# Loads asked for ahead, projections moved forward, and a transpose moved from TensorE to the DMA engines, in a two-layer transformer block

**Profile.** How to read it: one execution, slowest core, us unless ns; L and a number is a source line. 1 busy time by engine, 2 the same in 40 slices (tenths; PEclk the granted TensorE clock), 3 DMA queues, 4 the chain that set the end, 5 groups by cost and what they waited for, 6 DMA issues and landing times.

```text
span 2472.4 us, 44063 instructions; the slowest of 8 cores (2448.6 to 2472.4 us)
## 1 busy us (share of the span) xinstructions
PE 2089.7 (85%) x13865; PEld 1096.6 (44%) x14024; DVE 1283.5 (52%) x2328; ACT 905.4 (37%) x1906; POOL 384.8 (16%) x444
## 2 busy tenths in 40 slices
PE   2248995357899999989999798899998999989987
PEld 1123442123444555545455453354454554545444
DVE  4357995335545555464554534554546555464631
ACT  2232454124334354353543432433424344342420
POOL 0012331000012011020201200203213031121203
PEclk9569997665999999999999998999999999999999
DMA  6866556666277485745637763264262442625333
GB/s 162 190 163 129 129 136 127 86 142 120 86 185 145 156 171 128 208 116 172 153 108 192 126 186 103 94 224 149 85 213 90 142 164 84 218 73 181 110 124 116
DMA packets 122805, 351.46 MB, mean 142 GB/s; under 512 B 20186, under 2 KB 40282, under 8 KB 120472
## 3 DMA queue, kind: packets, MB, share of 16 engines
q1 hardware_dynamic: 100728, 239.47, 30.8%
q0 software_dynamic: 21856, 109.16, 22.1%
HBM read 342.20 MB, written 86.86 MB: 174 GB/s over the span
## 4 chain that ended last, share of the span: by engine, by line
PE 64%; DVE 12%; DMA 7%; issue 6%; DVEq 5%; ACT 4%; SPq 1%; ACTq 0%; POOL 0%; another core or an unknown queue 0%; POOLq 0%
PE pg L1260 28%; PE pg L1273 10%; PE pa L1137 5%; PE pa L1183 3%; DMA wqkvb<-xs 3%; PE pt L1195 3%; PE pa L1228 3%; PE pa L1171 3%; DMA xTb<-xT_sp 2%; PE pa L1186 2%; DVEq L1455 2%; DVE ng L1605 2%; DVE bst L1453 2%; DVE xin L1644 1%; DVEq L1513 1%
## 5 line engine op out<-in xcount | busy, mean ns | idle before, releaser
L1260 PE MATMUL pg<-hT,w1r 128*128 128x384 bf16 (+1 forms) x4224 | 708.4, 326 | 0.4
L1260 PEld LDWEIGHTS pg<-hT,w1r 128*128 128x128 bf16 x4224 | 407.9, 98 | 282.9 <-issue 18.5
L1273 PE MATMUL pg<-w2s,ms 128*128 128x512 bf16 (+1 forms) x1568 | 433.2, 383 | 12.8 <-DVE ms L1686 7.6
L1686 DVE SCALAR_TENSOR_TENSOR ms<-pg,b1b,gl 128x384 bf16<-128x384 f32 (+1 forms) x264 | 163.2, 618 | 417.6 <-PE pg L1260 417.6
L1391 ACT ACTIVATE pr<-pa,ng 128x640 bf16<-128x640 f32 (+4 forms) x304 | 229.4, 754 | 409.1 <-DVE ng L1605 374.0
L1421 ACT ACTIVATE gl<-pg,b1b 128x384 bf16<-128x384 f32 (+1 forms) x264 | 153.3, 581 | 477.5 <-PE pg L1260 477.4
L1605 DVE TENSOR_REDUCE ng<-pa 128x1 f32<-128x640 f32 (+4 forms) x304 | 234.8, 772 | 178.8 <-PE pa L1186 175.5
L1195 PE MATMUL pt<-identb,pr 128*128 128x128 bf16 (+1 forms) x1408 | 132.5, 224 | 65.5 <-DVE pT L1614 31.4
L992 POOL TENSOR_TENSOR rs<-rs,b2b 128x512 f32<-128x512 f32 (+1 forms) x76 | 96.6, 1273 | 533.5 <-DMA rs<-mid_sp 532.5
L1273 PEld LDWEIGHTS pg<-w2s,ms 128*128 128x128 bf16 (+1 forms) x1672 | 132.1, 97 | 80.5 <-issue 13.4
L1195 PEld LDWEIGHTS pt<-identb,pr 128*128 128x128 bf16 (+1 forms) x1408 | 96.7, 100 | 143.3 <-issue 113.4
(11 more groups left out here) (157 smaller groups left out, 2428.3 us busy)
## 6 DMA issues: line engine op xcount, KB each, us to landing
w1r<-w1b_sp SPq DMA_DIRECT2D x264, 512.0 KB, 4.4
w1b_sp<-w POOLq DMA_DIRECT2D x14, 1536.0 KB, 17.4
mid_sp<-xin POOLq DMA_DIRECT2D x72, 256.0 KB, 2.7
rs<-mid_sp SPq DMA_DIRECT2D x72, 256.0 KB
wqkvb<-xs SPq DMA_DIRECT2D x32, 512.0 KB, 7.1
x2r<-xs SPq DMA_DIRECT2D x22, 512.0 KB, 6.2
xTb<-xT_sp SPq DMA_DIRECT2D x26, 384.0 KB, 6.7
xf_sp<-x2r POOLq DMA_DIRECT2D x18, 512.0 KB, 6.8
```

The source lines that it names most:

```text
L1260: mm = t.matmul(pg[:, 512 * q:512 * q + w], w1r[n % RW1][:, 1024 * q + 128 * c:1024 * q + 128 * c + 128], hT[:, 388 * c + c0:388 * c + c0 ...
L1273: mm = t.matmul(pg[0:X.m, 512 * hf:512 * hf + 512], ms[:, 388 * j + q0:388 * j + q0 + X.m], w2s[:, DIM * j + 512 * hf:DIM * j + 512 * hf + ...
L1686: v.scalar_tensor_tensor(out=ms[:, c0:c0 + w], in0=pg[:, 512:512 + w], scalar=b1[l][:, NJ + i:NJ + i + 1], in1=gl[n % 2][:, 0:w], op0=OP.a ...
```

**Timings so far.**

| what | value |
|---|---|
| median of 3 runs | 2473.22 us (2472.7 to 2479.0) |
| time of the profiled execution | 2473.96 us |
| its span, the slowest core | 2472.4 us |
| spans of the 8 cores | 2448.6 to 2472.4 us |
| TensorE matmul, busy | 2089.7 us (85%) |
| VectorE, busy | 1283.5 us (52%) |
| ScalarE, busy | 905.4 us (37%) |
| chain that ended last, by engine | PE 64%, DVE 12%, DMA 7%, issue 6% |

**Task.**

```
x = x + outer_attention(layernorm(x))          # 16 heads, 64 summaries as keys
y = layernorm(x)
for l in range(2):                             # the two layers
    h = shift_token(y)                         # half of the channels one token back
    q, k, v = split(h @ wqkv[l])               # 8 heads of 64
    q, k = l2norm(q) * qs, l2norm(k) * ks      # then rotary with xpos
    sim = q @ k.T * 8; sim = where(mask, -big, sim)   # window of 512, one back
    attn = softmax(sim)
    y = y + (attn @ v) @ wo[l]
    h = layernorm(shift_token(y)) * lg + lb
    a, g = split(h @ w1[l] + b1[l])
    y = y + (a * gelu(g)) @ w2[l] + b2[l]
x = x + y
```

**Change tried.** It does three things. The first six tiles of x are asked for before the list begins, the constants one per tile instead of all at tile 8, and the folded weights and the projection weights at other tiles than before. The first three groups of projections have an order of their own: the first two are loaded when the outer loop is at its end, into two buffers for the activations (one in memory of `ms`), the projections of the first group begin inside the loop, and those of the third are laid among the second's. In the second layer, `T` and `C` go: SyncE issues a transposing DMA (`D`) from `pr` to `pT`, four buffers each, and `A` follows `S` by four slots instead of three. The first layer keeps `T`, `C` and its three slots. The buffers of `kx` and the rotation now share memory with `pr` and `pT`.

```diff
@@ -35,6 +35,7 @@
 NG = 6
 RING = 1152
 RW1 = 5
+NB1 = 4
 OTW = 392
 T0 = (-508, 1280)
 
@@ -179,7 +180,6 @@
         o.put(k)
     for i in range(4):
         o.put("oxl", i=i)
-    o.put("wqld", l=0)
     for i in range(8):
         o.put("f_a", i=i)
     for i in range(8):
@@ -210,11 +210,50 @@
             o.put("ox2", i=i - 3)
         if i in (5, 12, 19):
             o.put("w1c", l=0, i=i // 7)
-    o.put("ph", i=0)
+        if i == 2:
+            o.put("wqld", l=0)
+        for kind, at in first_kv(i):
+            o.put(kind, **at)
 
 
 def kv_groups_of(f):
     return [0, 1, 2] if f == 0 else [8, 9] if f == 6 else [f + 2] if f < 6 else [f + 3]
+
+
+def first_kv(i):
+
+    at = [[dict(g=g, h=h, i=p) for h, p in kv_jobs(g)] for g in range(3)]
+    vp = [[("vp", dict(g=g, i=q)) for q in range(KVG[g].wd // 128)] for g in range(3)]
+    kq, kr, kn = ([[(kind, a) for a in at[g]] for g in range(3)] for kind in ("kq", "kr", "kn"))
+    kx = [[("kx", dict(g=g, i=q)) for q in range(5)] for g in range(3)]
+    if i == NWT - 1:
+        return [("kvl", dict(g=0)), ("kvl", dict(g=1))]
+    if i == NWT:
+        return vp[0]
+    if i == NWT + 1:
+        return kq[0][0:2]
+    if i == NWT + 2:
+        return kr[0][0:2] + kq[0][2:4]
+    if i == NWT + 3:
+        return kr[0][2:4] + kx[0][0:1] + vp[1][0:1] + [("kvl", dict(g=2))]
+    if i == NWT + 4:
+        return kx[0][1:3] + vp[1][1:3]
+    if i == NWT + 5:
+        return kx[0][3:5] + kq[1][0:2]
+    if i < NWT + 6:
+        return []
+    out = kn[0]
+    for g in (1, 2):
+        for j in range(8):
+            out = out + [kr[g][j]] + kq[g][j + 2:j + 3]
+            if j % 2 == 1 and 4 * (g - 1) + j // 2 < 5:
+                q = 4 * (g - 1) + j // 2
+                out = out + [("w1c", dict(l=0, i=3 + q, v=QK0[g] + j + 1))]
+        if g == 1:
+            for q in range(5):
+                out = out + [kx[1][q]] + (vp[2] + kq[2][0:2])[q:q + 1]
+            out = out + kn[1]
+    return out + kx[2] + kn[2]
...
@@ -281,7 +320,8 @@
     l, nxt = f // NG, f + 1
     lo, hi = (W2N0[f], W2N0[f + 1]) if f >= 0 else (0, 0)
     units = [(k, h) for k in GT[nxt] for h in range(HEADS)] if nxt < 2 * NG else []
-    slots = len(units) + 3 if units else 2 * (hi - lo)
+    lag = 3 if nxt < NG else NB1
+    slots = len(units) + lag if units else 2 * (hi - lo)
     parts = [(n, j) for n in range(lo, hi) for j in range(NJ)]
     out, first, later, at_part, started = [], {}, {}, 0, []
 
@@ -318,24 +358,26 @@
             q = 3 * f + k // 8
             at = dict(l=1, j0=HEADS * units[k][0] + units[k][1])
             out.append(("w1c", dict(i=q, **at)) if q < 8 else ("w2c", dict(i=q - 8, **at)))
-        if 0 <= k - 2 < len(units):
+        if 0 <= k - 2 < len(units) and nxt < NG:
             out.append(("T", dict(i=units[k - 2][0], h=units[k - 2][1])))
             out.append(("C", dict(i=units[k - 2][0], h=units[k - 2][1])))
         if f == NG - 2 and k in (5, 13, 16, 21):
             out.append(("wqp", dict(i=(5, 13, 16, 21).index(k), v=HEADS * units[k][0] + units[k][1])))
         if k < len(units):
             out.append(("S", dict(i=units[k][0], h=units[k][1])))
+            if nxt >= NG:
+                out.append(("D", dict(i=units[k][0], h=units[k][1])))
         ffn(half)
         out += first.get(k, [])
         if started and started[0] < parts[min(at_part, len(parts) - 1)][0]:
             n = started.pop(0)
             out.append(("xc", dict(i=n)))
             later.setdefault(min(k + 1, slots - 1), []).append(("xt", dict(i=n)))
-        if 0 <= k - 3 < len(units):
-            out.append(("A", dict(i=units[k - 3][0], h=units[k - 3][1])))
+        if 0 <= k - lag < len(units):
+            out.append(("A", dict(i=units[k - lag][0], h=units[k - lag][1])))
         ffn(goal)
-        if 0 <= k - 3 < len(units):
-            at, h = units[k - 3]
+        if 0 <= k - lag < len(units):
+            at, h = units[k - lag]
             if h == HEADS - 1:
                 out.append(("ov", dict(i=at)))
...
@@ -356,13 +398,7 @@
 def whole_order():
     o = Order()
     outer_part(o)
-    conv = 3
-    for piece in kv_beats(0):
-        for kind, at in piece:
-            o.put(kind, **at)
-        if any(kind == "kr" for kind, at in piece) and o.count["kr"] >= 4 * (conv - 2) and conv < 8:
-            o.put("w1c", l=0, i=conv, v=o.count["kr"])
-            conv += 1
+    o.put("ph", i=0)
     o.put("b2ld", l=0)
     for n in range(RW1):
...
     of = [BY["vp", n].a for n in range(V0[KV0[l] + g + 1])]
     return [max(a for a in of if a % 2 == q) // 2 + 1 for q in range(2)]
+
+
+NU0 = HEADS * (NT // 2)
+
+
+def pr_no(u):
+
+    return u % 3 if u < NU0 else u % NB1
+
+
+def pT_no(u):
+
+    return 3 + u % 2 if u < NU0 else NB1 + u % NB1
+
+
+def pT_in(u):
+
+    return 16 * ((u - NU0) // NB1 + 1)
 
...
@@ -657,28 +716,28 @@
         e1.close()
 
 
-        w2s = sbt("w2s", [128, NJ * DIM], BF16)
         kr = sbt("kring", [128, 4 * RING], BF16)
         vr = sbt("vring", [128, 9 * 512], BF16)
         qb = sbt("qb", [128, 4 * 388], BF16)
-        rot = sbt("rotb", [128, 4 * GW], BF16)
-        xTb = sbt("xTb", [128, 8 * GW], BF16)
+        rot0 = sbt("rotb", [128, 4 * GW], BF16)
+        xTb0 = sbt("xTb", [128, 8 * GW], BF16)
         sq = [sbt(f"sq{i}", [128, GW], BF16) for i in range(2)]
         raw = [sbt(f"raw{i}", [128, GW], BF16) for i in range(2)]
-        t2 = [sbt(f"t2{i}", [128, GW], BF16) for i in range(2)]
-        nx, ny = (sbt(nm, [48, GW], F32) for nm in ("nx", "ny"))
-        prs = sbt("pr", [128, 1920], BF16)
-        rhl = prs[0:48, 4 * GW:5 * GW]
-        pr = [prs[:, 640 * i:640 * i + 640] for i in range(3)]
-        na, nb = (prs.bitcast(F32)[0:48, GW * i:GW * i + GW] for i in range(2))
-        pT = [sbt(f"pT{i}", [128, 640], BF16) for i in range(2)]
+        prs = sbt("pr", [128, 1280 * NB1], BF16)
+        pbuf = [prs[:, 640 * i:640 * i + 640] for i in range(2 * NB1)]
+        na, nb, nx, ny = (prs.bitcast(F32)[0:48, GW * i:GW * i + GW] for i in range(4))
+        rhl = prs[0:48, 8 * GW:9 * GW]
+        t2 = [prs[:, GW * i:GW * i + GW] for i in (9, 10)]
+        ms = sbt("ms", [128, NJ * 388], BF16)
+        xTb = [xTb0, ms[:, 0:8 * GW]]
+        rot = [rot0, ms[:, 8 * GW:12 * GW]]
+        w2s = sbt("w2s", [128, NJ * DIM], BF16)
         ng = sbt("ng", [128, 28], F32)
         oT = sbt("oT", [128, 4 * OTW], BF16)
         xin = [sbt(f"xin{i}", [128, DIM], F32) for i in range(2)]
         hn = sbt("hn", [128, DIM], BF16)
         on = hn[:, 0:512]
         hT = sbt("hT", [128, 8 * 388], BF16)
-        ms = sbt("ms", [128, NJ * 388], BF16)
         gl = [sbt(f"gl{i}", [128, 388], BF16) for i in range(2)]
         w1r = [sbt(f"w1r{i}", [128, 2048], BF16) for i in range(RW1)]
...
         def sync_program(sy):
+            consts = ((bqf, bq_d), (bkf, bk_d), (bvf, bv_d), (oleft, oleft_d),
+                      (bob, bo_d[0:1, :].partition_broadcast(128)),
+                      (sel.rearrange("p (j r) -> p j r", j=8), sel_d),
+                      (spread.rearrange("p (j r) -> p j r", j=8), spread_d), (swapm, swap_d), (maskt, masks_d),
+                      (minit, mini_d), (zc, zc_d), (qk[0], qk_d[0]), (qk[1], qk_d[1]), (lgb[0], lgb_d[0]),
+                      (lgb[1], lgb_d[1]), (b1[0], b1_d[0]), (b1[1], b1_d[1]))
+            sy.dma_start(out=xr[0], in_=xs_d[0]).then_inc(s_x[0], 16)
             sy.dma_start(out=ident, in_=ident_d).then_inc(s_c0, 16)
-            sy.dma_start(out=xr[0], in_=xs_d[0]).then_inc(s_x[0], 16)
             sy.dma_start(out=ind, in_=ind_d).then_inc(s_c0, 16)
+            for j in range(1, 6):
+                sy.dma_start(out=xr[j], in_=xs_d[j]).then_inc(s_x[j], 16)
             for s in STEPS:
                 k, i, n, l = s.kind, s.i, s.n, s.l
                 if k == "x":
-                    if 0 < i < 5:
-                        sy.dma_start(out=xr[i], in_=xs_d[i]).then_inc(s_x[i], 16)
                     j = i + 5
-                    if j < NXT:
-                        if j >= 6:
-                            sy.wait_ge(s_xn, j - 5)
+                    if 6 <= j < NXT:
+                        sy.wait_ge(s_xn, j - 5)
                         sy.dma_start(out=xr[j % 6], in_=xs_d[j]).then_inc(s_x[j % 6], 16)
-                    if i == 8:
-                        for dst, src in ((sel.rearrange("p (j r) -> p j r", j=8), sel_d),
-                                         (spread.rearrange("p (j r) -> p j r", j=8), spread_d), (swapm, swap_d), (maskt, masks_d), (minit, mini_d), (zc, zc_d),
-                                         (oleft, oleft_d), (qk[0], qk_d[0]), (qk[1], qk_d[1]), (lgb[0], lgb_d[0]),
-                                         (lgb[1], lgb_d[1]), (b1[0], b1_d[0]), (b1[1], b1_d[1]), (bqf, bq_d),
-                                         (bkf, bk_d), (bvf, bv_d), (bob, bo_d[0:1, :].partition_broadcast(128))):
-                            sy.dma_start(out=dst, in_=src).then_inc(s_c1, 16)
```

(85 more changed lines are left out.)

**Forecast.** Three stages with different limits: waits for x tiles, waits for activation loads, and TensorE's pace in the second layer, with transposing-transfer throughput near its limit. 2473 - 10 - 70 - 35 = 2358 us, between 2290 and 2440.

**Outcome.** The edit saved 3.2% of the run time.

The changed kernel took 2400.5 us (median of 4 executions, 2380.02 to 2404.46) against 2474.0 us: a ratio of 0.9683, 95% interval 0.9634 to 0.9732. It is faster by 73 us. Ratios are used to compare kernels, because they leave out executions in which the four cores of one die ran some per cent longer at a lower clock (in the later measurement one of five of the changed kernel, at a mean clock of 0.79, and three of ten of the kernel before beside it, at 0.80 to 0.86). "The changed kernel" is the change as given; its first trace is of core 7 (span 2396.2 us), the trace of the repeat is of core 1 (span 2380.8 us).

The account below looks back on a forecast made before the run.

Parts of the forecast that it names:

- layer gain: Second layer: the range allowed for a gain there between nothing and about 80 us; the central figure was 35 us.
- The opening: First stage, waiting for tiles of x: six tiles asked for at once and constants spread remove no bytes; 10 us off.
- The first projections: Second and third activation loads: waits of 18.18 and 32.77 us go, about 20 us of vector work hides; 70 us off.
- The serial steps: First projections: about 20 us of serial vector work hides as the second group's root steps overlap the third group's projections.
- The second layer: 680 transposes leave TensorE, 64 us of work; transposing transfers near their throughput limit, with stalls, leave 35 us gained.
- the 2.3 us and 7 us: Second layer: a transposing transfer must sustain one per 2.3 us and may take about 7 us from issue to landing.
- The strongest way to a slower kernel: Second layer: transfers needing 4 us or more of queue stretch 136 heads, some +190 us, about 2580 us; slower overall 0.14.

**Why the prediction was right or wrong.**

The main cause of the outcome is that three separate waits on the path were shortened, and that they add. The changed kernel, measured a second time (called the repeat here), had the ratio 0.9614. With the first three groups of projections put back behind the outer loop the ratio was 0.9779, so the early projections are worth 41 us. With the second layer's transposes put back on TensorE it was 0.9767: 38 us. With the opening's loads put back late it was 0.9691: 19 us. Each of these is uncertain by some 10 us. The sum is 98 us, give or take some 20, and the kernel's gain by its ratio is 95. On the first measurement, ratio 0.9683 and 73 us, the kernel took some 17 us more; a granted clock of 0.81 went with it, which came to some cores near the end of the first layer and made the feed-forward product there 13.5 us longer.

The prediction said faster, 2358 us, between 2290 and 2440. The direction and the range held, at 2400.5 and at 2383.4 us. Its centre was 42 us and 25 us too low. Its own terms give less than the range: with a layer gain of nothing to 80 us the sum runs from 2313 to 2393 us, and 2400.5 lies outside that.

**The opening: 10 us forecast, 17 to 19 measured.** The forecast saw that no bytes go, and so expected little. But the engines that move them had been idle in part. The first two stretches of 40 us, in the kernel before and in the repeat, where six tiles are asked for at once (window, its us, busy us and count of PE, PEld, DVE, ACT and POOL, then clock, DMA share, GB/s):

```profile
0.00:40.00 40.00, 4.01 (x20) 1.92 (x20) 9.94 (x17) 4.25 (x11) 1.02 (x7) 1.00 0.68 158
40.00:80.00 40.00, 18.08 (x110) 8.79 (x110) 21.92 (x40) 14.79 (x31) 1.09 (x2) 0.83 0.80 179
```

```profile
0.00:40.00 40.00, 11.43 (x80) 5.91 (x80) 22.24 (x41) 12.13 (x27) 1.02 (x7) 0.83 0.94 232
40.00:80.00 40.00, 20.28 (x122) 10.06 (x120) 24.88 (x45) 16.70 (x36) 1.09 (x2) 0.65 0.99 237
```

The DMA share, the last but one number, went from 0.68 and 0.80 to 0.94 and 0.99, and the first outer score product came 22 us earlier. The term was too small because the rate, which the page before shows beside a DMA share of six to eight tenths, was taken as fixed. The Trainium skill, page "DMA: Bandwidth & Descriptors", section "Issuing engines are not separate DMA queues", says that transfers started by different engines run on the same 16 DMA engines, and that starting them from several engines saves only time at the issue. No run here moves loads to another issuer; what the windows show is that more loads asked for ahead fill those engines. Tiles, constants and weights were moved together, and which of them gives the gain was not separated.

**The first projections: 70 us forecast, 41 measured. This is the term that was mis-sized.** Its mechanism held: the waits for the second and third load went. Its price did not. The forecast took 18.2 and 32.8 us, together 51, from rows that count a load from its issue to its landing, as time "with nothing else to do". On that core, the slowest, TensorE was still working during a part of them, and its idle time before the two projections that read these loads was 13.0 and 22.1 us, 35 in all; the median of the 8 cores is 28. In the changed kernel it is 1.5 us at most on every core. The wait for the first load, which the forecast did not count, stayed: 14 us before, 10 us in the first measurement, 13 in the repeat (medians of the cores). The loads of the first two groups are issued only when the outer loop's last score product is done, and TensorE takes its work in order. On core 7 the first load was issued at 354 us, TensorE worked on until 364.5 us and then stood for 18.0 us at the first projection, with the work of the loop's last tiles behind it. The serial steps that the forecast put at 20 us were worth 20: the waits at the spreading of the inverse roots fell from 23.3 to 9.1 us, and those for ScalarE's copies of transposed tiles from 8.9 to 3.1. Together this is the 47 us (50 in the first measurement) by which the stretch from the last outer score product to the first score product fell; TensorE's busy time in it, 75 us, stayed the same.

Then 9 us (14 in the repeat) were handed back in the next stretch, the first attention, for which the forecast has no term. There TensorE's waits at the transposes for VectorE rose from 7 us to 16 (20 in the repeat), because VectorE stood for 10.8 us (core 7; 13.5 on core 1 of the repeat) at a tile of the residual, a wait that the kernel before does not have. SyncE issues the load of the fourth group's activations ahead of this tile. Its queue, in the changed kernel's trace on core 7:

```profile
451.66 3.42 SPq L891 DMA_DIRECT2D w1r<-w1b_sp  x5
462.14 28.30 SPq L914 DMA_DIRECT2D xTb<-xT_sp  x2
490.50 7.11 SPq L918 DMA_DIRECT2D rotb<-rot  x1
497.65 1.25 SPq L932 DMA_DIRECT2D xin<-xf_sp  x1
```

Two issues took 28.3 us, where the same two took 1.5 us at 405 us, and the residual tile landed at 505.6 us, though the first score product had run at 475.8 us. With the projections put back late, this stretch was 103.4 us again, as in the kernel before. Why the queue stood is open. The two issues came 7 us after five loads of 512 KB, but in the same trace the issues of the second load of activations stood for 22.2 us with only the first load and its constants just ahead of them, and in the kernel before an issue right behind the third load stood for 25.0 us. No run changes what stands ahead.

**The second layer: 35 us forecast, 38 measured, but for another reason than given.** That the two numbers are close is luck. The forecast counted 64 us of transposes and expected the DMAs' throughput, near its limit, to keep 29 of them. The 64 us are there: with the transposes on TensorE, their line was busy for 62.7 us in the second layer, and 27 us of waits stood before it (medians of the 8 cores, over the six gaps that hold this attention). The DMAs were far from the limit. A transposing transfer of up to 160 KB, in the changed kernel:

```profile
L877 SPq DMA_TRANSPOSE pr<-pr x152: 1071/1187/3804, 1482.0 to 2277.9; - x152
...
  PE pv L1292: 9.9, 7
...
DMA to landing us min/median/max: 2.2/3.1/7.8
```

It is issued in 1.19 us and lands in 3.1 us at the median, against the 2.3 us and 7 us that it was allowed, and TensorE waited for 7 of the 152. One such case, in the repeat on core 1, where the first transposes of a group come behind a load of activations:

```profile
1769.86 0.92 SPq L914 DMA_DIRECT2D xTb<-xT_sp  x2
1770.82 0.58 SPq L918 DMA_DIRECT2D rotb<-rot  x1
...
1771.84 2.07 SPq L877 DMA_TRANSPOSE pr<-pr  x1
...
1778.83 0.31 PE L1292 MATMUL pv<-vring,pr 128*128 128x64 bf16 x5 [1.52 <-DMA pr<-pr]
```

All such waits were 12 us on that core, and with no transposes of any kind the second layer's gaps were 12.5 us shorter still. What kept the rest is not the DMAs: even without them the gaps fell from 526.9 to 476.2 us, 50.7 us and not the 90 of busy time and waits together. Of the missing 39 us, some 19 are longer waits for VectorE's normalized rows (21.6 us without any transposes, 10.7 with them on TensorE) and for ScalarE's exponentials (15.1 and 7.2), medians of the 8 cores over the same gaps; the transposes had covered them. For the other 20 the traces give a part: a group of five transposes counts as 0.44 us busy, but the next score product started 0.38 us after it, so the 120 such groups free some 7 us less than their busy time says. The remainder was not broken down. So two errors nearly cancelled: the DMAs were feared for 29 us and cost 12, and the longer waits of other engines were not counted.

The Trainium skill, page "VectorE: DVE Perf Modes", section "The three transpose paths", gives 1309 ns for a DMA transpose of 128x128. Five of them end to end would be an estimate of 6.5 us for a transfer; the landing of 3.1 us at the median shows that a transfer of five blocks does not take five times that figure.

**The strongest way to a slower kernel** was a transfer that needs 4 us or more of the queue. It did not come, at 1.19 us for the issue; the rate of transfers issued back to back without a pause was not measured.

**What was not foreseen** is the clock. It is on no line of the profile before, and no step of the prediction could have had it. The same file ran once with it in three of four executions (2397.8 to 2404.5 us, against 2380.0 us), and once, four executions at 2382.4 to 2386.4 us, without a sign of it. What brings it on stays open: the change as a whole had it and did not have it, and none of its parts was tied to it.

**What to carry to other kernels.**

Gains at different places of the path added here, so price each from its own stretch, and check with one kernel per part. Price a wait by the idle time of the engine that waits, and not by the time from a load's issue to its landing, in which the engine can be at work. A load moved forward in the list hides no more than the work that the engine does between its issue and its first reader: look at when the load can be issued, and at what stands behind the reader. A part taken off a busy engine is worth its busy time less the waits for other engines that it covered; a kernel that leaves the part out shows that floor. And where a stage gains by the trace and the time does not follow, measure the unchanged file again and look at each core's clock before forming a theory.

**What the runs showed of the hardware.**

- A granted clock of 0.81, neither of TensorE's two levels, held for most of about 160 us (1359 to 1521 us on core 0) on six of eight cores while the two others ran at 1.00, with TensorE busy throughout in both. In the same trace it also lay on cores 6 and 7 alone, in nine short stretches between 412 and 571 us. The Trainium skill, page "TensorE: Matmul & The Clock Gate", section "Seeing it yourself", names a third level at 13/16 of full speed (0.8125), from a limit on peak current. The level agrees. The page has it for a whole die once a third core of it runs dense matmuls, and for as long as the load lasts; here it came to pairs of cores (two, two and two of the six, within 16 us), ended, and was absent from the other seven traces of these kernels.
- A DMA transpose from SBUF to SBUF of up to 128x640 in bf16 took 1.19 us to issue (3.80 at most) and 3.1 us to land (7.8 at most), at the median of 152.
- SyncE can stand at an issue: 28.3 us for two that took 1.5 us elsewhere, a few us after five loads of 512 KB, and 22.2 us for two right behind a load of activations.
- With more loads asked for ahead, the 16 DMA engines of a core went from 158 and 179 GB/s to 232 and 237 GB/s in the first two stretches of 40 us, with all 8 cores loading.
